# Four layer norms moved from ScalarE to GpSimd in a five-engine pipelined transformer kernel

## The diff under test

The mean is subtracted and the scale applied in one GpSimd instruction behind each power; VectorE's factor (`negmean`), its event and ScalarE's `norm` go. GpSimd's lags are counted from another point of its round, and the lists of GpSimd, ScalarE, TensorE and VectorE are put in a new order.

```diff
--- before.py
+++ after.py
@@ -47,7 +47,7 @@
 SETUP_V = SETUP_Q + TAPS * HC + TAPS + 3
 
 EVENTS = """x_stats x_rstd x1_stats x1_rstd x2_stats x2_rstd x3_stats x3_rstd
- x_nmr x1_nmr x2_nmr x3_nmr a_xn a_T a_XT a_qkv a_q a_k a_v a_S a_max a_P a_recip a_PT a_PTs a_O a_x1 a_xb
+ a_xn a_T a_XT a_qkv a_q a_k a_v a_S a_max a_P a_recip a_PT a_PTs a_O a_x1 a_xb
  x_bn x1_bn x2_bn x3_bn x_var x1_var x2_var x3_var
  b_xn b_T b_XT b_gx b_q b_k b_GX b_Q b_K b_th b_sg b_cmp b_rank b_mask b_wv b_VP b_V
  b_S b_max b_E b_PT b_P b_O b_OS0 b_OS1 b_recip b_cf
@@ -163,7 +163,7 @@
         x_in = [sem("x_in0"), sem("x_in1")]
         c_in = [sem("c_in0"), sem("c_in1")]
         y_out = [sem("y_out0"), sem("y_out1")]
-        passed = {"pe": sem("pe_passed"), "dve": sem("dve_passed")}
+        passed = {"pe": sem("pe_passed"), "dve": sem("dve_passed"), "pool": sem("pool_passed")}
         w_setup = sem("w_setup")
         w_in = sem("w_in")
         zeroed = sem("zeroed")
@@ -285,6 +285,17 @@
                         s + "_rstd")
                 return part
 
+            def norm(s, tiles, o, done_, free):
+
+                def part(t, i):
+                    need(pool, s + "_rstd", t + 1)
+                    need(pool, free, t)
+                    gate(pool, "pool")
+                    b = stat[s][i]
+                    sig(nc.gpsimd.tensor_scalar(o[:, :], tiles[i][:, :], b[:, 6:7], b[:, 9:10], ALU.subtract, ALU.mult),
+                        done_)
+                return part
+
             def a_bias(t, i):
 
                 pool.wait_ge(x_in[i], tile_dmas(t, i))
@@ -339,10 +350,13 @@
                 m = jmask4[:, :].unsqueeze(1).unsqueeze(3).broadcast_to([P, 2, J4, SEQ])
                 sig(nc.gpsimd.tensor_tensor(c_KM[:, :, :, :], k, m, ALU.mult), "c_KM")
 
+            a_norm, b_norm = norm("x", xin, a_xn, "a_xn", "a_T"), norm("x1", x1, b_xn, "b_xn", "b_T")
+            c_norm, d_norm = norm("x2", x2, c_xn, "c_xn", "c_T"), norm("x3", x3, d_xn, "d_xn", "d_q2")
             rstd_x, rstd_x1, rstd_x2, rstd_x3 = (rstd(s) for s in stat)
             run(pool, [
-                (4, c_spread), (2, b_vgates), (2, b_vprod), (-1, rstd_x), (0, a_bias), (3, rstd_x2), (1, rstd_x1),
-                (4, c_bias_add), (2, b_coef), (2, z_prod), (4, rstd_x3)])
+                (3, b_vprod), (0, rstd_x), (5, c_bias_add), (1, a_bias), (0, a_norm), (2, rstd_x1), (4, rstd_x2),
+                (2, b_norm), (4, c_norm), (3, b_coef), (3, z_prod), (4, c_spread), (5, rstd_x3), (2, b_vgates),
+                (5, d_norm)])
 
         @block.scalar
         def _(act):
@@ -509,31 +523,18 @@
                 need(act, "c_out", t)
                 copy(c_OT[:, :], c1[:, 0:P], "c_OTs")
 
-            def norm(s, tiles, o, done_, free):
-
-                def part(t, i):
-                    need(act, s + "_nmr", t + 1)
-                    need(act, s + "_rstd", t + 1)
-                    need(act, free, t)
-                    b = stat[s][i]
-                    sig(nc.scalar.activation(o[:, :], tiles[i][:, :], ACT.Identity, bias=b[:, 10:11], scale=b[:, 9:10]),
-                        done_)
-                return part
-
             def d_scale(t, i):
                 need(act, "d_sc", t + 1)
                 need(act, "d_GTs", t)
                 sig(nc.scalar.activation(d0[:, P:2 * P], d_xn[:, :], ACT.Identity, bias=posround[:, :],
                                          scale=d_s[:, 3:4]), "d_q2")
 
-            a_norm, b_norm = norm("x", xin, a_xn, "a_xn", "a_T"), norm("x1", x1, b_xn, "b_xn", "b_T")
-            c_norm, d_norm = norm("x2", x2, c_xn, "c_xn", "c_T"), norm("x3", x3, d_xn, "d_xn", "d_q2")
             c_exps0, c_exps1, c_pt0, c_pt1 = c_exps(0, c0), c_exps(1, c1), c_pt(0, c0), c_pt(1, c1)
             run(act, [
-                (2, b_qs), (5, d_xt), (4, c_exps0), (2, b_exp), (4, c_exps1), (2, b_pt), (4, c_pt0), (1, a_pt),
-                (3, z_t), (3, c_masks), (4, c_pt1), (0, a_norm), (5, d_tanh), (2, b_os), (1, b_norm), (4, c_ot),
-                (0, a_xt), (1, b_xt), (3, c_norm), (0, a_qkvs), (1, b_gxs), (3, c_xt), (1, b_tanh), (1, b_sigmoid),
-                (5, d_gt), (3, c_ks), (3, c_vs), (4, d_norm), (3, c_qs), (1, b_ks), (0, a_exp), (4, d_scale)])
+                (4, c_exps0), (2, b_exp), (4, c_exps1), (2, b_pt), (4, c_pt0), (3, z_t), (4, c_pt1), (0, a_xt),
+                (3, c_masks), (5, d_tanh), (2, b_os), (4, c_ot), (0, a_qkvs), (1, b_xt), (0, a_exp), (3, c_xt),
+                (1, b_gxs), (3, c_ks), (3, c_qs), (1, b_tanh), (1, b_sigmoid), (5, d_gt), (3, c_vs), (0, a_pt),
+                (1, b_qs), (4, d_scale), (1, b_ks), (4, d_xt)])
 
         @block.tensor
         def _(pe):
@@ -754,10 +755,10 @@
 
             c_turnp0, c_turnp1 = c_turnp(0, c0), c_turnp(1, c1)
             run(pe, [
-                (1, b_queries), (5, d_down), (3, c_scores), (4, d_turn), (1, b_scores), (0, a_turnp),
-                (4, d_hidden), (3, c_turnp0), (1, b_turnp), (2, z_turn), (3, c_turnp1), (0, a_mix), (2, z_down),
-                (3, c_values), (1, b_values), (-1, a_turn), (3, c_turno), (0, b_turn), (3, c_down), (-1, a_proj),
-                (0, b_gatevals), (2, c_turn), (-1, a_scores), (4, d_turng), (2, c_proj), (0, b_keys)])
+                (3, c_proj), (5, d_turng), (1, b_keys), (1, b_queries), (5, d_down), (3, c_scores), (4, d_turn),
+                (1, b_scores), (4, d_hidden), (3, c_turnp0), (1, b_turnp), (2, z_turn), (3, c_turnp1), (0, a_mix),
+                (2, z_down), (3, c_values), (-1, a_turn), (1, b_values), (3, c_turno), (-1, a_proj), (3, c_down),
+                (0, b_turn), (-1, a_scores), (-1, a_turnp), (2, c_turn), (0, b_gatevals)])
 
         @block.vector
         def _(dve):
@@ -832,6 +833,7 @@
 
                 def part(t, i):
                     need(dve, s + "_bn", t + 1)
+                    need(dve, {"x": "a_xn", "x1": "b_xn", "x2": "c_xn", "x3": "d_xn"}[s], t - 1)
                     gate(dve, "dve")
                     sig(v.bn_aggr(stat[s][i][:, 6:8], stat[s][i][:, 0:6]), s + "_stats")
                 return part
@@ -841,15 +843,6 @@
                 def part(t, i):
                     need(dve, s + "_stats", t + 1)
                     sig(v.tensor_scalar(stat[s][i][:, 8:9], stat[s][i][:, 7:8], LN_EPS, None, ALU.add), s + "_var")
-                return part
-
-            def negmean(s):
-
-                def part(t, i):
-                    need(dve, s + "_rstd", t + 1)
-                    need(dve, {"x": "a_xn", "x1": "b_xn", "x2": "c_xn", "x3": "d_xn"}[s], t - 1)
-                    b = stat[s][i]
-                    sig(v.tensor_scalar(b[:, 10:11], b[:, 6:7], b[:, 9:10], -1.0, ALU.mult, ALU.mult), s + "_nmr")
                 return part
 
             def a_max(t, i):
@@ -1004,19 +997,17 @@
             d_grsc = clipped(12, 2 * QCLIP, 8, "d_gam", "d_grs", "d_acc")
             d_grcp = inverse(11, 12, "d_grs", "d_gsc", "d_g2")
             d_absmax, d_gabsmax = absmax(d_xn, 0, "d_xn", "d_am"), absmax(d1, 8, "d_g", "d_gam")
-            nmr_x, nmr_x1, nmr_x2, nmr_x3 = (negmean(s) for s in stat)
             c_max0, c_max1 = c_maxes(0, c0), c_maxes(1, c1)
             bn_x, bn_x1, bn_x2, bn_x3 = bn("x", xin), bn("x1", x1), bn("x2", x2), bn("x3", x3)
             aggr_x, aggr_x1, aggr_x2, aggr_x3 = (aggr(s) for s in stat)
             vareps_x, vareps_x1, vareps_x2, vareps_x3 = (vareps(s) for s in stat)
             run(dve, [
-                (1, a_recip), (2, b_maxes), (4, c_max1), (-1, bn_x), (0, nmr_x), (-1, aggr_x), (3, z_sum),
-                (2, b_vsum), (3, z_end), (-1, vareps_x), (3, bn_x2), (1, a_end), (3, aggr_x2), (1, bn_x1),
-                (3, vareps_x2), (1, aggr_x1), (4, c_recips), (1, vareps_x1), (4, c_normalise), (1, nmr_x1),
-                (2, b_recips), (5, d_silu), (3, nmr_x2), (5, d_gabsmax), (4, c_end), (5, d_grsc), (5, d_grcp),
-                (5, d_gscale), (4, bn_x3), (4, aggr_x3), (1, b_compare), (4, vareps_x3), (1, b_ranks), (4, nmr_x3),
-                (4, d_absmax), (1, b_masks), (4, d_rsc), (0, a_max), (4, d_rcp), (4, d_unscale), (5, d_end),
-                (3, c_max0)])
+                (4, c_max1), (-1, bn_x), (-1, aggr_x), (2, b_maxes), (1, a_recip), (3, z_sum), (2, b_vsum),
+                (-1, vareps_x), (3, z_end), (1, a_end), (1, bn_x1), (3, bn_x2), (1, aggr_x1), (3, aggr_x2),
+                (1, vareps_x1), (4, c_recips), (3, vareps_x2), (4, c_normalise), (5, d_silu), (2, b_recips),
+                (0, a_max), (5, d_gabsmax), (4, c_end), (5, d_grsc), (5, d_grcp), (4, bn_x3), (4, aggr_x3),
+                (4, vareps_x3), (5, d_gscale), (1, b_compare), (1, b_ranks), (1, b_masks), (5, d_end),
+                (4, d_absmax), (4, d_rsc), (4, d_rcp), (4, d_unscale), (3, c_max0)])
 
 
 # ---- launch: one core; inputs and outputs as the reference has them ----
```

## The computation

```python
def _layernorm(x, axis=-1, eps=1e-05):
    m = jnp.mean(x, axis=axis, keepdims=True)
    v = jnp.var(x, axis=axis, keepdims=True)
    return (x - m) / jnp.sqrt(v + eps)

x = x + _L0_xattn_ref(_layernorm(x), ctx_1024, ctx_1024, ...)      # a: one head, softmax(q k^T) v
x = x + _L0_ffn_ref(_layernorm(x), ...)                            # b, z: 8 heads, 5 experts, top 2 gates on v and out
x = x + _L1_xattn_ref(_layernorm(x), ctx_1024, ctx_1024, mask, ...) # c: 16 heads of 8
x = x + _L1_ffn_ref(_layernorm(x), ...)                            # d: quantised linear, conv of 3, silu, linear
```

## Baseline

| | |
|---|---|
| time, median of 3 runs | 1441.97 us (1439.08 to 1443.24) |
| the profiled execution: its own time, its span | 1441.4 us, 1439.6 us |
| TensorE (PE) busy | 1238.6 us, 86% |
| VectorE (DVE) busy | 1050.6 us, 73% |
| ScalarE (ACT) busy | 1063.6 us, 74% |
| GpSimd (POOL) busy | 867.7 us, 60% |
| chain that ended last | POOL 50%, issue 32%, PE 8%, DVE 4%, ACT 4% |
| on that chain | b_VP 17%, z_P 17%, the powers (st_x L284) 8% |
| granted TensorE clock | 0.972 of full speed |

### Its profile

One profiled execution on the slowest core, in us unless ns is written; L12 is line 12 of the kernel. 1 busy time (PEld: TensorE's weight loads), 2 busy tenths in 40 slices (PEclk: granted clock), 3 DMA queues, 4 the chain that ended last, 5 costly groups with the idle time before them and its releaser, 6 DMA issues.

```text
span 1439.6 us, 41643 instructions
## 1 busy us (share of the span) xinstructions
PE 1238.6 (86%) x13012; PEld 905.6 (63%) x13012; DVE 1050.6 (73%) x3433; ACT 1063.6 (74%) x3713; POOL 867.7 (60%) x721
## 2 busy tenths in 40 slices
PE   2688988998998899899889988988898998889876
PEld 1466666666666666666666666666666666666653
DVE  4457777777777876777777787787778777877762
ACT  0467877877787786787778778777877887787753
POOL 1465666676566656667656665766676576667530
PEclk9888999999999998999999999999999999999986
DMA  3000000000000000000000000000000000000000
GB/s 76 12 13 9 17 9 15 15 12 10 15 15 7 15 15 7 15 15 13 8 15 15 8 14 15 15 7 15 15 9 13 15 15 7 15 15 12 5 7 6
DMA packets 42706, 19.65 MB, mean 14 GB/s; under 512 B 6885, under 2 KB 42279, under 8 KB 42666
## 3 DMA queue, kind: packets, MB, share of 16 engines
q1 hardware_dynamic: 39578, 17.70, 4.3%
q10 hardware_dynamic: 3088, 1.46, 0.4%
HBM read 14.95 MB, written 4.19 MB: 13 GB/s over the span
## 4 chain that ended last, share of the span: by engine, by line
POOL 50%; issue 32%; PE 8%; DVE 4%; ACT 4%; POOLq 1%; DMA 1%; SPq 0%; ACTq 0%; DVEq 0%
POOL b_VP L307 17%; POOL z_P L326 17%; POOL st_x L284 8%; PE bank L560 6%; POOL c_KM L340 2%; POOL a_xb L292 2%; POOL c_xb L331 2%; PE bank L563 1%; POOL b_cf L314 1%; ACT d_xn L519 1%; POOL b_wv L298 1%; ACT c_E L476 1%; POOLq L175 1%; DVE z L908 1%; ACT c_V L356 1%
## 5 line engine op out<-in xcount | busy, mean ns | idle before, releaser
L284 POOL TENSOR_TENSOR st_x<-st_x,halfneg 128x1 f32<-128x1 f32 x256 | 138.4, 548 | 459.4 <-DVE st_x L843 459.3
L326 POOL TENSOR_TENSOR z_P<-b_O,b_cf 128x2560 f32<-128x2560 f32 x64 | 290.7, 4542 | 5.2 <-POOL b_cf L314 0.2
L307 POOL TENSOR_TENSOR b_VP<-b_wv,b_GX 128x2560 f32<-128x2560 f32 x64 | 286.6, 4479 | 5.0
L476 ACT ACTIVATE c_E<-bank,c_max 128x64 f32<-128x64 f32 x1024 | 230.3, 393 | 12.1 <-DVE c_max L900 8.8
L560 PE MATMUL bank<-W1K,d_XP 128*128 128x512 f32 x384 | 188.3, 628 | 0.0
L356 ACT ACTIVATE b_O<-bank 128x260 f32<-128x260 f32 x128 | 42.6, 384 | 113.5 <-PE bank L560 113.5
L560 PEld LDWEIGHTS bank<-W1K,d_XP 128*128 128x128 f32 x384 | 69.9, 195 | 79.4 <-issue 79.4
L457 ACT ACTIVATE b_E<-bank,b_max 128x64 f32<-128x64 f32 x512 | 114.7, 391 | 4.1 <-DVE b_max L895 4.1
L563 PE MATMUL bank<-ident,z_Z 128*128 128x128 f32 x192 | 35.5, 294 | 80.8 <-DVE z_Z L912 74.7
L908 DVE TENSOR_TENSOR z<-z_P 128x1280 f32<-128x1280 f32 x64 | 97.5, 1523 | 0.0
L852 DVE TENSOR_SCALAR st_x<-st_x 128x1 f32<-128x1 f32 x256 | 52.7, 206 | 61.2 <-POOL st_x L284 61.2
(11 more groups left out here) (172 smaller groups left out, 3494.9 us busy)
## 6 DMA issues: line engine op xcount, KB each, us to landing
cin<-ctx_dram SPq DMA_DIRECT2D x128, 64.0 KB, 1.9
xin<-x_dram SPq DMA_DIRECT2D x64, 64.0 KB, 1.7
out_dram<-y SPq DMA_DIRECT2D x64, 64.0 KB, 1.6
mrow<-mask_dram SPq DMA_DIRECT2D x64, 0.1 KB
w1raw<-w_dram SPq DMA_DIRECT2D x1, 256.0 KB
w2raw<-w_dram SPq DMA_DIRECT2D x1, 256.0 KB
m_wq<-m_wq_dram ACTq DMA_DIRECT2D x1, 256.0 KB, 4.6
m_wk<-m_wk_dram ACTq DMA_DIRECT2D x1, 256.0 KB, 4.7
```

The costliest lines, as they stand in the source:

```text
L284: sig(nc.gpsimd.tensor_tensor(stat[s][i][:, 9:10], stat[s][i][:, 8:9], halfneg[:, :], ALU.pow), s + "_rstd")
L307: sig(nc.gpsimd.tensor_tensor(b_VP[:, :, :, :], g, v, ALU.mult), "b_VP")
L326: sig(nc.gpsimd.tensor_tensor(z_P[:, :, :, :], a, c, ALU.mult), "z_ZP")
L476: last = nc.scalar.activation(c_E[:, h, g % J4, g // J4, :], bk[:, g * SEQ:(g + 1) * SEQ], ACT.Exp, bias=c_max[:, h, g:g + 1])
```

## Forecast, written ahead of the run

The chain of waits through GpSimd was taken to bound the 20.86 us round: +1.05 us for norms, less 0.2 and some 0.5 us, leaves about +0.3; 69 x 0.3 is 21 us, giving 1462 us, range 1412 to 1522.

## On the chip

The edit cost 13.0% of the run time.

The changed kernel takes 1627.88 us (median of 4 runs, 1626.56 to 1630.64) against 1441.58 us, a ratio of 1.1296 (95% interval 1.1274 to 1.1319): 186.3 us, or 13%, slower, and above the range that was given. All executions named in this document ran in the same state but one, of 1579.18 us, which stands in the median and the range of its kernel and not in its ratio.

What follows compares the result with a forecast made beforehand.

Steps and rivals of the forecast that it cites:

- a loss of 0.3 us per round: Whole round: +1.05 us for three norms, less 0.2 and some 0.5 us given back, leaves about +0.3 us.
- the idle stretch: GpSimd after b_VP: 6.55 us idle while VectorE sums z and b_V and only then gives the variance of x.
- The last stretch: GpSimd from z_P's end to the next b_VP: 2.49 us before, predicted to stay near 2.5 us with the fourth norm.
- the old wait for the mask: GpSimd before the next b_VP: this wait goes, so the fourth norm and moved c_KM fit in near 2.5 us.
- What is given back: Before z_P: variance of x precedes z_end (0.2 us); factors, earlier store and load start the sums some 0.5 us sooner.
- The first stretch: GpSimd from b_VP (4.48 us) through 6.55 us idle; earlier variance and sums were to shorten it by 0.2 and 0.5 us.
- The price of a norm on GpSimd: Each of four GpSimd norms estimated at 0.35 us, between b_cf's 0.25 us and a_xb's 0.45 us.
- The middle stretch: GpSimd between the idle stretch and z_P: three norms stand there, adding 1.05 us.
- TensorE's waits cost nothing in the likeliest case: TensorE at a_P's turn waits out maximum and exponential (0.37 us): nothing allowed; with y's end, stretches range to +1.2 us.
- The order's turn of a_P directly behind the scores: TensorE's list: a_P's turn waits for maximum and exponential (0.37 us) with little else to do; a risk, priced at nothing.

## Afterwards

### Why the prediction was wrong

The prediction said 1462 us, from a loss of 0.3 us per round. The direction was right, and the size missed by a factor of nine: the loss is 186.3 us.

The main cause of the 186 us is the move of the norms to GpSimd. A norm takes 0.80 us there, and all four stand in a row of GpSimd work of 10.8 us on the chain that decides when the next round begins. It costs twice: once as length of the round, and once through TensorE, which waits 81.6 us in all for the quantised d_xn and runs for about 7 us of every second round near the 1.2 GHz level. With each norm cut from 0.80 to 0.40 us the changed kernel took 1536.5 us, 91 us less; with TensorE's waits filled with products that nothing reads it took 1547.7 us, 80 us less, at a mean clock of 0.972 instead of 0.913. The two gains overlap, since a shorter norm also shortens the wait (81.6 to 30.2 us), and are not to be added.

The new order of the lists is a second limit that lies close below. With the norms moved and the old order kept the kernel was slower still, 1726.6 us, so the order is no rival to the move; with the new order and the norms left on ScalarE it took 1567 us. The 186 us have no single division between the two: shorter norms alone gave back 91 us, one place of the order undone alone gave back nothing, and both together gave back 142 us.

Point by point:

- **The chain of waits runs through GpSimd, with b_VP and the idle stretch behind it: true before the change, only in part after it.** In the changed kernel the chain leaves GpSimd with d_xn and comes back at the norm of x, when TensorE has turned the a_xn before it and so freed its buffer; b_VP is not on it in the rounds read. GpSimd's own way is not much shorter: in the full-clock round it waits only 0.27 us there. Whether a second buffer for a_xn would help was not tried.
- **The stretches of the round.** In the full-clock round of 22.42 us (691.26 to 713.68) it is 9.94 us from b_VP to the power for x, 5.42 us to z_P, 4.54 us for z_P and 2.52 us to the next b_VP. Before, it was 11.07, 2.76, 4.54 and 2.49 us. The last stretch had been predicted as staying near 2.5 us, with d_xn in it, and did: c_KM, the power, b_wv and d_xn fill it without the old wait for the mask.
- **What is given back, 0.7 us from an earlier variance of x and earlier sums: about right.** The first stretch is 1.13 us shorter in that round, and 0.71 us (11.07 to 10.36 us) in the one that follows.
- **The price of a norm on GpSimd (0.35 us): wrong, the first step that failed.** The estimate was placed between two rows of other operations, 0.25 us for an instruction of 40 columns and 0.45 us for an add of two 128x128 inputs. An instruction with one input and two scalars for each row took 0.80 us, above both. The middle stretch grew by 2.66 us, where 1.05 us had been allowed. Three norms at 0.80 us are 2.4 us of it. Put into the sum that had given 0.3 us, 1.35 us more for three norms gives 1.65 us a round where the full-clock rounds show 1.56 us (22.42 less 20.86). That they lie so close is in part luck: the first stretch gave back 0.4 us more than had been allowed, and the middle one took 0.26 us more than the three norms. The Trainium skill, in "GPSIMD Engine Reference", section "Engine selection", calls one-input elementwise work on this engine "roughly line-rate" and two-input work about twice as slow as VectorE's; here the one-input form was the slower one, 0.80 against 0.45 us for the same tile, and the measurement decides.
- **TensorE's waits cost nothing in the likeliest case: wrong, the second step.** They were named as a risk, but priced only as idle time. Each round now has 1.3 to 1.4 us without a product in front of d_q's turn, and in every second one about 7 us at a mean clock of 0.53 follow. Why only in every second one was not found. The scores of b take 1.97 us there and 1.15 us at full clock, the six hidden-layer products 4.67 us and 2.84 us. That round is 25.36 us long, 2.94 us over its neighbour, which makes 1.47 us a round on average. From 716.3 to 721.5 us the clock reads 0.50; the lower level being half of the higher agrees with "TensorE: Matmul & The Clock Gate" of the Trainium skill, section "What's actually happening", which has 1.2 and 2.4 GHz as the two levels.
- **The two together** make 1.56 + 1.47 = 3.03 us a round in the middle of the run. Over the whole run the norm of b shows (1539.7 - 42.2) / 63 = 23.77 us a tile against (1360.2 - 40.9) / 63 = 20.94 us, 2.83 us; the kernel before has an odd round with a lower clock too (one of 24.70 us from 549.74 us on, at 0.79).
- **The new order: a cause that hides.** With b's maxima taken ahead of the statistics of x, the kernel with short norms fell from 1536.5 to 1485.8 us, and the changed kernel did not move (1628.3 us). Behind the norms there is a second loop of nearly the same length, from y's end through the store, the load of x and its statistics to b's maxima and exponentials. The order's turn of a_P directly behind the scores, which the prediction named, does make TensorE wait 56.0 us in all for a_P, with the norms on ScalarE and on GpSimd. What it alone costs in time was not tried.

The norms on ScalarE in the new lists still took 1567 us because of the same second loop, as far as the trace shows: GpSimd has 2% of its chain, the loads have 7% and TensorE 49%, as with the short norms (1%, 8%, 53%). That kernel was not run with b's maxima first, and its norms' places were chosen by hand. The 42 us that the best variant (short norms, maxima first, 1485.8 us) still lacks to the kernel before are not divided; its clock is 0.947, and TensorE waits 30.1 us for d_q, 56.0 us for a_P and 61.5 us for b_PT, the copy of b's turned exponentials.

### What to carry to other kernels

Before moving work to another engine, find a row of that very operation form there, not one of the same size with another form; without one, let the range reach to twice the nearest row. A longer piece on the engine that closes the round is paid in full, and if TensorE waits at its end, price the work behind that wait at the half clock as well, as the upper end of the range: here every second round had it, and filling the waits gave back 43% of the loss (80.2 of 186.3 us). And with several loops of nearly the same length, undoing one change shows nothing until the longest is cut: judge an order in the kernel whose longest loop is gone.

### What the hardware showed that was not expected

- GpSimd: one input of 128x128 with a subtract and a multiply by row scalars 0.797 us; product with a broadcast column 0.399 us; add of two full tiles 0.454 us.
- TensorE: extra products that nobody reads made the kernel 80 us faster. Twelve of them (1.49 us) in front of one wait and six in front of another held the granted clock at full level (1.00 in the two rounds read), where every second round had had it at 0.53 for about 7 us.
- Once it has begun, the alternation is regular: 22.42 and 25.36 us in turn, and 23.98 and 27.22 us with the norms moved and the old lists. In the changed kernel TensorE waits for d_q about as long where the clock falls behind the wait (1.38 us) as where it does not (1.27 us).
